# One ring of six PSUM banks with separately placed streams, and score passes of two attentions side by side in 32 rows each

**Profile.** The page is one execution under the profiler, slowest core; times in us unless marked ns, Lnnn a source line. Parts: engine busy times, 40 slices in busy tenths (PEclk is TensorE's granted clock), DMA queues, the critical chain, the costliest instruction groups (busy, mean ns, idle before and its releaser), DMA issues.

```text
span 821.8 us, 12623 instructions
## 1 busy us (share of the span) xinstructions
PE 679.1 (83%) x3950; PEld 418.6 (51%) x3950; DVE 391.8 (48%) x1251; ACT 453.8 (55%) x971; POOL 204.8 (25%) x234
## 2 busy tenths in 40 slices
PE   6886897989889789988898899888989967849860
PEld 3734342543544365446554655455447636839750
DVE  4416512761575266436633663475436624443325
ACT  2442874686487467746873687467746633325430
POOL 3002000203202220332142214221322334263330
PEclk8577799999989999999999999999999989778995
DMA  8400000000000611221122112211222427744949
GB/s 237 101 0 1 13 1 1 14 1 27 1 14 14 186 41 39 81 84 49 59 68 78 49 50 77 78 36 43 81 82 81 140 88 281 278 144 136 295 156 303
DMA packets 41905, 72.03 MB, mean 88 GB/s; under 512 B 7092, under 2 KB 27102, under 8 KB 41840
## 3 DMA queue, kind: packets, MB, share of 16 engines
q1 hardware_dynamic: 33184, 60.65, 24.2%
q0 software_dynamic: 4416, 8.48, 3.0%
q10 hardware_dynamic: 4240, 2.10, 0.9%
HBM read 60.03 MB, written 16.42 MB: 93 GB/s over the span
## 4 chain that ended last, share of the span: by engine, by line
PE 55%; issue 14%; ACT 13%; DVE 7%; DMA 6%; POOL 4%; SPq 2%; ACTq 0%; POOLq 0%; DVEq 0%
PE T L1162 10%; PE W L1222 7%; PE W L1227 6%; PE AC L1173 6%; PE Y L1184 5%; ACT W L594 5%; ACT te L601 4%; PE W L1133 3%; POOL Xs L522 3%; PE W L1088 3%; DMA fw<-fwd 2%; PE W L1090 2%; PE W L1089 2%; DVE nm L890 1%; PE W L1114 1%
## 5 line engine op out<-in xcount | busy, mean ns | idle before, releaser
L601 ACT ACTIVATE te<-T 128x1024 f32<-128x1024 f32 x128 | 131.7, 1029 | 88.8 <-PE T L1162 87.8
L1162 PE MATMUL T<-qk 64*128 64x512 f32 x768 | 129.8, 444 | 10.8 <-ACT te L601 10.7
L565 POOL DMA_INDIRECT Z<-ys,fr x72 | 74.5, 1035 | 194.1 <-DVE ys L1018 173.4
L655 ACT ACTIVATE hs<-W,fw 128x128 f32<-128x128 f32 x260 | 74.3, 371 | 78.4 <-PE W L1222 76.1
L594 ACT ACTIVATE W<-W,nm 128x512 f32<-128x512 f32 x128 | 85.4, 671 | 22.3 <-DVE nm L890 21.9
L1162 PEld LDWEIGHTS T<-qk 64*128 64x128 f32 x768 | 66.5, 194 | 55.3 <-issue 42.7
L522 POOL DMA_INDIRECT Xs<-rows,posu x64 | 62.7, 979 | 119.2 <-DVE posu L730 101.9
L890 DVE TENSOR_REDUCE nm<-W 128x1 f32<-128x512 f32 x128 | 82.4, 683 | 19.5 <-PE W L1121 19.1
L1222 PE MATMUL W<-fx,fw 128*128 128x128 f32 x520 | 72.4, 283 | 16.5 <-issue 8.0
L1222 PEld LDWEIGHTS W<-fx,fw 128*128 128x128 f32 x520 | 65.5, 195 | 29.6 <-issue 27.9
L588 ACT ACTIVATE xe<-W 128x512 f32<-128x512 f32 x128 | 69.1, 603 | 18.5 <-PE W L1133 17.7
(11 more groups left out here) (238 smaller groups left out, 974.4 us busy)
## 6 DMA issues: line engine op xcount, KB each, us to landing
fw<-fwd SPq DMA_DIRECT2D x65, 578.0 KB, 3.9
fr<-Xs SPq DMA_DIRECT2D x72, 65.0 KB, 2.0
fwd<-in_w SPq DMA_DIRECT2D x2, 2048.0 KB, 14.8
qk<-Z SPq DMA_DIRECT2D x8, 512.0 KB, 7.5
qk<-fwd SPq DMA_DIRECT2D x7, 578.0 KB, 8.7
xin<-in_xT SPq DMA_DIRECT2D x8, 256.0 KB, 2.6
out<-te ACTq DMA_DIRECT2D x8, 256.0 KB, 4.9
Z<-ys,fr POOLq DMA_INDIRECT x72, 3.7
```

The costliest lines, as they stand in the source:

```text
L565: g.indirect_dma_start(Z, bass.IndirectOffsetOnAxis(ap=fr[:, i % RBUF, P:P + 1].bitcast(U32), axis=0), ys[:, i % YBUF, :], None, bounds_ch ...
L601: a.activation(te[:, at:at + 2, :], T[:], ACT.Tanh, scale=0.5 * float(DK) ** -0.5).then_inc(te_ready, 1)
L655: ins = a.activation(hs[:, i % 2, f, :], W[:, slot(s), tile(f)], ACT.Relu, bias=weights_of(i)[:, FW_B1 + f:FW_B1 + f + 1])
L1162: ins = mm(T[:, r, :], kp[head, j, tile(t)], qp[head, j, :], start=part == 0, stop=part == 2)
```

**Starting point.**

- median of 3 runs: 823.93 us (821.41 to 824.67)
- the profiled execution: 823.65 us, span of the trace 821.8 us
- mean granted TensorE clock: 0.918 of full speed
- busy: PE / ACT / DVE / POOL: 679.1 / 453.8 / 391.8 / 204.8 us
- 380 to 460 us: PE / ACT / DVE / POOL of 80 us: 71.72 / 51.62 / 41.88 / 22.30 us

**Computes.**

```python
# 1. tokens: four attentions per image, q and k of width 8, v of width 64
_attn(q, k, v): softmax(einsum('blm', q, k) / sqrt(8)) @ v      # l, m = 512
ecg_out = attn(ecg w4, pcg w5, pcg w6) + alpha * attn(ecg w1, ecg w2, ecg w3)
pcg_out = attn(pcg w10, ecg w11, ecg w12) + gamma * attn(pcg w7, pcg w8, pcg w9)
h = concat([cls_tok, concat([ecg_out, pcg_out], -1)], 1)        # 513 tokens
# 2. heads: 8 heads, q and k of width 64, v = x (width 16), no softmax
x = layernorm(h)
attn = sigmoid(einsum('bhid,bhjd->bhij', (x @ Wq) / 8 + bias, x @ Wk))
h = h + attn @ v
# 3. experts: top 2 of 8, each 128 -> 512 -> relu -> 128, weighted by softmax shares
h = h + moe(layernorm(h), Wr, br, W1, b1, W2, b2)
```

**Change tried.** The two banks `T` go into the ring, which has six banks, and steps with two banks (`max`, `exp`, `tanh`) take an even place in it; an odd place that is skipped stays unused for that turn, and one semaphore count frees both banks. The keys are one array `kz` of 128 rows without masks: a score pass of attention a contracts over the 32 rows of a alone, and two passes, of two attentions, are issued one after the other into two banks. The 16 steps `max` of an image become 8, with one reduction on VectorE over both banks and two exponentials on ScalarE; `exp` has one exponential over both banks. GpSimd makes no masked copies. In the plan the projections (PROJ) are a stream apart from HEADS, the planned times of all streams (SPANS, LENGTH, LONG) and the shares of the expert tiles (SHARE) have other values, and `weave` takes a step only when the steps it needs (`needs`) have been taken. `S`, used in the setup, lies in `Y`. Renamings and waits that follow from this are left out of the diff.

```diff
--- before
+++ after
@@ -95,9 +93,9 @@
     return c
 
 
-RING, XRING, TRING = 4, 8, 8
+RING, XRING, TRING, OUTS = 6, 8, 8, 4
 HALVES, PAIRS = 2, H // 2
-W_SLOTS = {"k": 1, "q": 1, "v": 1, "max": 1, "shift": 1, "norm": 1, "exp": 2, "xT": 1, "tk": 1, "tq": 1, "qp": 1, "kp": 1,
+W_SLOTS = {"k": 1, "q": 1, "v": 1, "max": 2, "shift": 1, "norm": 1, "exp": 2, "tanh": 2, "xT": 1, "tk": 1, "tq": 1, "qp": 1, "kp": 1,
            "mix": 1, "yT": 1, "logits": 1, "rank": 1, "ft": 1, "fu": 1, "fy": 1}
...
@@ -114,34 +112,30 @@
     exp0 exp1 exp2 av0 av1 exp3 exp4 av2 av3 ot0 exp5 exp6 av4 av5 exp7 av6 av7 ot1 norm0 norm1 ln1 xT xp
 """
 FIRST_HALF = parse("""
-    k q v0 setup0 v1 max0 max1 max2 max3 max4 max5 max6 max7 setup1 max8 max9 max10 max11 max12 max13 max14
-    max15 setup2 neg shift setup3 qshift rcp setup4 setup5
+    k q v0 setup0 v1 max0 max1 max2 max3 setup1 max4 max5 max6 max7 setup2 neg shift setup3 rcp setup4 setup5
 """ + EXPS)
 TOKENS = parse("""
-    k q v0 v1 max0 max1 max2 max3 max4 max5 max6 max7 max8 max9 max10 max11 max12 max13 max14 max15 neg shift qshift rcp
+    k q v0 v1 max0 max1 max2 max3 max4 max5 max6 max7 neg shift rcp
 """ + EXPS)
+PROJ = parse("tk tq qp0 kp0 qp1 kp1 qp2 kp2 qp3 kp3")
 HEADS = parse("""
-    tk tq qp0 kp0 qp1 kp1 tanh0 tanh1 qp2 tanh2 av0 tanh3 kp2 tanh4 av1 tanh5 qp3 tanh6 av2 tanh7 kp3 tanh8 av3 at0 tanh9
-    tanh10 av4 tanh11 tanh12 av5 tanh13 tanh14 av6 tanh15 av7 at1
+    tanh0 tanh1 tanh2 use0 tanh3 tanh4 use1 tanh5 tanh6 use2 tanh7 tanh8 use3 at0 tanh9 tanh10 use4 tanh11 tanh12 use5
+    tanh13 tanh14 use6 tanh15 use7 at1
 """)
-HEADS = [("use" if k == "av" else k, i) for k, i in HEADS]
 ROUTE = parse("mix mid lnb yT logits topa topb topc topd rank pos")
 SCHED = parse("scha schb schc schd")
 CLASS = parse("cls0 clp0 cls1 cls2 clp2 cls3 clp3 cls4 cls5 clp5 cls6")
-LENGTH = {"k": 2.5, "q": 2.0, "v": 1.5, "max": 0.8, "neg": 2.5, "shift": 3.5, "qshift": 2.0, "rcp": 1.0, "exp": 1.8, "av": 1.2,
-          "ot": 0.0, "norm": 3.0, "ln1": 5.0, "xT": 3.0, "xp": 3.0, "tk": 0.7, "tq": 1.0, "qp": 1.0, "kp": 1.0, "tanh": 2.2,
-          "use": 1.1, "at": 1.0, "mix": 3.5, "mid": 5.0, "lnb": 4.0, "yT": 3.0, "logits": 4.0, "topa": 2.5, "topb": 2.5,
-          "topc": 2.5, "topd": 3.0, "rank": 2.0, "pos": 1.5, "scha": 1.5, "schb": 1.5, "schc": 1.5, "schd": 1.5, "cls": 3.0,
-          "clp": 1.0, "setup": 1.0, "ft": 1.0, "fu": 2.0, "fy": 2.0}
-LONG = {("v", 1): 3.0, ("max", 15): 2.5, ("av", 7): 3.0, ("use", 7): 1.5, ("kp", 1): 2.5}
-
-
-SHARE = [0, 6, 12, 18, 24, 33]
-
-
-LONG.update({("tanh", 2 * u + 2): 0.0 for u in range(7)})
-LONG.update({("av", 2 * u): 0.0 for u in range(4)})
-LONG.update({("use", u): 3.3 for u in range(7)})
+LENGTH = {'k': 2.5, 'q': 2.0, 'v': 3.6, 'max': 0.56, 'neg': 2.5, 'shift': 5.5, 'rcp': 0.9, 'exp': 1.8, 'av': 1.2, 'ot': 0.0,
+          'norm': 3.0, 'ln1': 5.0, 'xT': 3.0, 'xp': 2.55, 'tk': 1.01, 'tq': 0.85, 'qp': 0.7, 'kp': 1.0, 'tanh': 2.54, 'use':
+          3.3, 'at': 0.0, 'mix': 1.55, 'mid': 3.0, 'lnb': 4.0, 'yT': 2.55, 'logits': 4.0, 'topa': 2.5, 'topb': 2.5, 'topc':
+          5.0, 'topd': 2.84, 'rank': 2.0, 'pos': 1.5, 'scha': 1.5, 'schb': 1.27, 'schc': 1.5, 'schd': 1.5, 'cls': 4.2,
+          'clp': 1.21, 'setup': 1.88, 'ft': 2.69, 'fu': 2.2, 'fy': 4.2}
+LONG = {('v', 1): 3.0, ('max', 7): 4.0, ('av', 0): 0.0, ('av', 2): 0.0, ('av', 4): 0.0, ('av', 6): 0.2, ('av', 7): 3.0,
+        ('tanh', 2): 0.0, ('tanh', 4): 0.0, ('tanh', 8): 0.2, ('tanh', 10): 0.14, ('tanh', 12): 0.0, ('tanh', 14): 0.2,
+        ('kp', 1): 3.4, ('v', 2): 4.32, ('v', 7): 0.28, ('exp', 0): 3.3, ('exp', 2): 1.53, ('qp', 6): 9.92}
+SPANS = {'proj': (-0.036, 0.496), 'heads': (0.205, 1.029), 'tokens': (0.03, 0.972), 'route': (1.06, 1.619), 'experts':
+         (-0.04, 0.961), 'class': (-0.78, -0.041), 'last route': (0.127, 0.361), 'last gap': (-0.034, 0.529)}
+SHARE = [0, 6, 12, 18, 24, 36]
 
 
 def experts(first, end):
...
@@ -156,30 +150,65 @@
     return LONG.get(s[:2], LENGTH[s[0]])
 
 
+def needs(k, i, n):
+
+    if k == "tanh":
+        return [("kp", i // 8 * 2 + i % 2, n)]
+    if k in ("qp", "kp") and n > 0:
+        return [("tanh", i // 2 * 8 + 6 + i % 2, n - 1)]
+    if k == "tk":
+        return [("xp", 0, n)] + [("mix", 0, n - 2)] * (n > 1)
+    if k == "at" and n > 0:
+        return [("mix", 0, n - 1)]
+    if k == "mix":
+        return [("at", 1, n)]
+    if k == "cls" and i == 0:
+        return [("tq", 0, B - 1)]
+    if k == "cls" and i == 5:
+        return [("pos", 0, B - 2)]
+    if k == "mix" and n == B - 1:
+        return [("cls", 6, B)]
+    if k == "ft":
+        return [("schd", 0, min(b for b in range(B) if i < (NT if b == B - 1 else STAGES[b])))]
+    return []
+
+
 def weave(*streams):
 
-    timed = []
-    for k, (steps, n, start, end) in enumerate(streams):
-        total, at = sum(map(length, steps)), 0.0
+    queues = []
+    for steps, n, start, end in streams:
+        total, at, timed = sum(map(length, steps)), 0.0, []
         for s in steps:
-            timed.append((start + (end - start) * at / total, k, (*s, n)))
+            timed.append((start + (end - start) * at / total, (*s, n)))
             at += length(s)
-    return [s for _, _, s in sorted(timed, key=lambda x: x[:2])]
+        queues.append(timed)
+    out, done = [], set()
+    while any(queues):
+        free = [q for q in queues if q and all(x in done for x in needs(*q[0][1]))]
+        s = min(free, key=lambda q: q[0][0]).pop(0)[1]
+        out.append(s)
+        done.add(s)
+    return out
 
 
 def plan():
+
+    def span(kind, b):
+        start, end = SPANS[kind]
+        return b + start, b + end
 
     streams = [([(k, i) for k, i in FIRST_HALF], 0, -0.6, 0.0)]
     for b in range(B):
-        streams.append((HEADS, b, b + 0.0, b + 1.03))
+        streams.append((PROJ, b, *span("proj", b)))
+        streams.append((HEADS, b, *span("heads", b)))
         if b + 1 < B:
-            streams.append((TOKENS, b + 1, b + 0.03, b + 1.0))
-            streams.append((ROUTE + SCHED * (b > 0), b, b + 1.06, b + 1.7))
+            streams.append((TOKENS, b + 1, *span("tokens", b)))
+            streams.append((ROUTE + SCHED * (b > 0), b, *span("route", b)))
         if 3 <= b:
-            streams.append((experts(SHARE[b - 3], SHARE[b - 2]), B, b + 0.05, b + 1.0))
-    streams.append((CLASS, B, B - 0.9, B - 0.1))
-    streams.append((ROUTE + SCHED, B - 1, B + 0.05, B + 0.5))
-    streams.append((experts(SHARE[B - 3], PARTIAL), B, B + 0.0, B + 0.5))
+            streams.append((experts(SHARE[b - 3], SHARE[b - 2]), B, *span("experts", b)))
+    streams.append((CLASS, B, *span("class", B)))
+    streams.append((ROUTE + SCHED, B - 1, *span("last route", B)))
+    streams.append((experts(SHARE[B - 3], PARTIAL), B, *span("last gap", B)))
     streams.append((experts(PARTIAL, NT), B, B + 0.5, B + 1.5))
     return with_loads(weave(*streams)) + [("sum", b, B) for b in range(B + 1)]
...
@@ -223,18 +252,25 @@
 
 def places():
 
-    w, nw = {}, 0
+    first, ready, read, before = {}, {}, {}, {}
+    count, last, at = [0] * RING, [None] * RING, 0
     for s in PLAN:
-        w[s] = nw
-        nw += W_SLOTS.get(s[0], 0)
-    return w
-
-
-W_AT = places()
+        n = W_SLOTS.get(s[0], 0)
+        if n:
+            at += at % n
+            k = at % RING
+            count[k] += 1
+            first[s], ready[s], read[s], before[s] = k, len(ready) + 1, count[k], [x for x in last[k:k + n] if x]
+            last[k:k + n] = [(k, count[k])] * n
+            at += n
+    return first, ready, read, before
+
+
+W_SLOT, W_READY, W_READ, W_BEFORE = places()
 
 
 def slot(s, j=0):
-    return (W_AT[s] + j) % RING
+    return W_SLOT[s] + j
...
@@ -583,22 +616,24 @@
                 elif kind == "exp":
                     pair = n * LT * 2 + i
                     wait(act, xe_used, pair - XRING // 2 + 1)
-                    for k in range(2):
-                        wait_full(act, s, k)
-                        a.activation(xe[:, (2 * pair + k) % XRING, :], W[:, slot(s, k), :], ACT.Exp
-                                     ).then_inc(w_read[slot(s, k)], 1)
+                    at = 2 * pair % XRING
+                    wait_full(act, s)
+                    a.activation(xe[:, at:at + 2, :], W[:, slot(s):slot(s) + 2, :], ACT.Exp).then_inc(w_read[slot(s)], 1)
                 elif kind == "max":
-                    t, at = divmod(i, ATT)
-                    c0 = at * ROWS + SHIFT
-                    wait(act, max_ready, n * LT * ATT + i + 1)
-                    a.activation(W[:, slot(s), :], W[:, slot(s), :], ACT.Exp, bias=nm[:, t, c0:c0 + 1],
-                                 accum_out=den[:, t, at // 2, at % 2:at % 2 + 1]).then_inc(w_read[slot(s)], 1)
+                    t, k = divmod(i, 2)
+                    wait(act, max_ready, 2 * LT * n + i + 1)
+                    for r in range(2):
+                        c0 = (2 * k + r) * ROWS + SHIFT
```

(116 more changed lines are left out.)

5 lines of the change are left out of this document (1 added, 4 removed).

**After the run.** Run time went down by 3.4%.

The changed kernel takes 796.34 us (median of 4 runs, 794.52 to 797.76) against 824.3 us for the kernel before in the same runs (821.41 to 829.66): a ratio of 0.966, 95% interval 0.963 to 0.969, 28 us less. 782 us with a range of 758 to 808 had been forecast.

A forecast was written before the change was run, and what follows sets the result against it. The prediction took TensorE to bound the kernel wherever the change acts. From 823.9 us it took 38 us for score passes and 4 us for masked copies, giving 782 us, range 758 to 808.

The forecast's parts named there:

- The kernel is bound by TensorE in the middle: Middle of the kernel: TensorE limits wherever the change acts, busy 71.72 of 80 us at a granted clock of 0.98.
- The score passes in 32 rows overlap like the head logits: TensorE's score passes: 101.8 us become 43, so 58 go, 51 on the path; a quarter becomes waits, leaving -38 us.
- The first image's masked copies go whole: Start of the kernel: four masked copies, 1.04 us each, lie ahead of the first score pass and vanish, -4 us.
- Merged exponentials save ScalarE 11 us: ScalarE's exponentials: 128 x 0.603 - 64 x 1.029 = 11 us saved, off the path, so not in the sum.
- Ring of six: Head logits: three pairs of banks remove TensorE's 10.7 us wait on ScalarE; blocking of other steps possible, so nothing counted.
- The strongest way to the other side: Six-bank ring acts as three, head logits queue, over 10 us per image become waits, ending at 832 us; slower: 0.05.
- The tail of the experts, after the last image, stays: Expert tiles after the last image: claimed unchanged, with no gain counted.

**Why the prediction came out as it did.**

The forecast of 782 us was 14 us too low, inside its range. The direction was right; that the number came so near is partly luck. The row part (score passes in 32 rows) and the masked copies, which the whole forecast gain of 42 us rested on, gave some 11 us, and some 16 us came from a stretch that was said to stay as it was.

**The kernel is bound by TensorE in the middle: right, but not by its time alone.** TensorE was busy 215.43 of 240 us before at a granted clock of 0.99, and 221.67 of 240 after at 0.90.

**The score passes in 32 rows overlap like the head logits, 128 pairs at 0.34 us, a gain of 58 us of TensorE's time, 38 us of the end: the mechanism was right, the term was mis-sized, and this is the step that failed first.** The passes fell from 101.8 to 72 us, not to 43. Two things are in the 29 us between. The price was that of the head logits, whose pairs come in threes (six matmuls in 0.97 us); a pair that stands alone takes 0.50 us at full clock, and 0.70 us over 128 rows. Weighted with the granted clock, slice by slice of 1 us, the passes would take 54 us at full speed, an estimate from the trace: that is 11 of the 29 us. The other 18 us are half clock: in every image of the middle TensorE's granted clock falls to 0.5 for some 17 us, beginning where the maxima are made and TensorE waits for ScalarE between the pairs. Putting 128 rows and masked copies back in the changed kernel costs 11 us (796.34 to 807.27), so row part and copies, forecast at 38 + 4 us, are worth 11. The forecast let a quarter of the saving turn into waits for other engines and nothing into the clock.

In the middle nothing is gained. From the fifth image's first matmul to the last image's, three images take 245.4 us before (288.3 to 533.7) and 245.5 us after (277.7 to 523.2), 81.8 us each. TensorE's busy time weighted with the granted clock, summed over slices of 1 us, is an estimate of its work at full speed: 72.5 us an image before, 68.1 after, and 70.8 in the changed kernel with 128 rows. So the work shrank by 4.4 us an image, of which the row part is 2.6, where 58/8 = 7.3 had been reckoned; and the busy time itself, at the clock that was granted, rose from 73.6 to 75.3 us an image. The clock took back all that the work gave. Why the two lengths agree so closely no run explains: in the changed kernel with 128 rows, too, an image takes 82.1 us, at a clock of 0.94, so a second limit near 82 us is not excluded, though once the clock is back at 1.00 TensorE is busy 48.44 of the 49.8 us that are left of an image.

In both orders the row part lowers the clock. In the kernel before, the row part alone took it from 0.99 to 0.87 and made the kernel slower, 843.54 us against 822.82; in the changed kernel, with 128 rows throughout, it rose from 0.90 to 0.94. That few rows do so without any overlap was shown once: with the maxima in 32 rows but the passes of a pair one after the other, the clock was 0.89 against 0.93 with 128 rows, and the time 806.77 us against 800.55. Not all of the fall is the rows: ring, pairs and order with 128 rows had already brought it from 0.99 to 0.94. Where the row part's gain does remain is ahead of the middle: against the same kernel with 128 rows, the third image starts at 134.4 us instead of 140.4 and the fifth at 277.7 instead of 287.1.

The Trainium skill, "TensorE: Matmul & The Clock Gate", Part 1, says that throttling is the default state and that activity releases it, with two states of 1.2 and 2.4 GHz. The trace agrees with the two levels: every 4 us slice here is at 0.50, at 1.00 or between them where it holds a change. The Trainium skill says in Part 3 of the same page that matmuls at different tile positions of the array run concurrently; here the transposed passes agree, two of them in 0.44 us (28.4/64) where two over 128 rows took 0.71 (45.4/64).

**The first image's masked copies go whole, -4 us: wrong.** The copies did go, but the first score pass starts at 16.33 us before and at 16.12 us after. In the kernel before they ran from 12.20 to 16.23 us beside the value projections and the setup, which the first pass stands behind in the plan, so 0.2 us came of 4 (0.5 counted from the first matmul, which started 0.28 us later after).

**Merged exponentials save ScalarE 11 us, off the path: off the path, yes.** The size came from count times mean, 128 x 0.603, where neighbouring ones overlap; busy time fell from 69.1 to 63.5 us, 5.6 us.

**Ring of six: 10.7 us of waits of the head logits counted as nothing, since a pair of banks that is taken for long blocks other steps: right in the wait, lucky in the sum.** TensorE's wait there stayed at 10.8 us, now for the exponentials of the maxima, which hold their pair, and its wait before the maxima rose from 17.2 to 28.4 us. Ring, pairs and merged exponentials in the old order made the kernel 28 us slower (851.6 us). The strongest way to the other side that the forecast named, a six-bank ring that acts as three, comes true in its sign without the new order, at 28 us and not 50. Its mechanism, head logits that queue, is not what cost it: TensorE's wait before them was 11.1 us there, hardly more than 10.8, and of the 4.1 us by which an image got longer 2.5 were busy time at a lower clock (0.95 against 0.99) and 1.7 idle. The forecast did not see that the order would be worth 44 us to this ring; the two nearly cancel up to the last image, which with 128 rows starts at 533.3 us against 533.7 before.

**"The tail of the experts, after the last image, stays": wrong, the second step that failed.** The stretch behind the first matmul of the last image went from 288.1 to 271.4 us, 16.7 of the 28 us gained, the larger part of the outcome. Its main cause is four values in the plan: how many expert tiles stand ahead of the end of the last image (36 in place of 33), and when the class tokens, the last routing and the remaining tiles come. Taking them back in the changed kernel costs 14.4 us (810.74 us); put alone into the kernel before they give 7.8 us (815.03 against 822.86). What they buy is idle time of TensorE: behind that matmul it stood idle 69.7 us before and 54.4 us after, 59.1 with the values alone in the kernel before and 65.4 with them taken back. The largest piece is the wait for the first token rows that a DMA reads back behind the routing of the last image: 9.11 and 9.22 us with the old values, 3.52 and 2.99 with the new ones. Two more stalls, of 6.92 us for the routing of the class tokens and 7.80 us for expert weights, are gone in the changed kernel too. The values stood in the diff, and the trace of the kernel before, where TensorE was busy 65.98 of 80 us from 620 us on and then 74.76 of 122, would have shown where to look. Which of the four matters most is open, since they were only moved together.

So the 28 us are some 11 from the row part, gained in the first four images, and some 16 from the last image and the gap behind it. The middle, where the change was meant to act and where TensorE's work did shrink by some 6%, gave nothing.

**What to carry to other kernels.**

Before a saving of TensorE's time is put on the end, look at the granted clock of the stretch it comes from: passes in 32 rows, in a stretch where TensorE waits for ScalarE in between, ran into 0.5 of full speed and gave all of it back. Take the price of a pair from pairs that stand as the new ones will: three in a row took 0.32 us each, one alone 0.50. Cut the trace at a fixed landmark (the same matmul of each image), so that each part of the span has its own gain. And read every number in a schedule as a change of its own: four of them were worth 8 us in the old kernel and 14 in the new one, the new matmuls 11.

**What was not expected of the hardware.**

With order, copies, instruction count and columns the same and no overlap in either, matmuls over 32 rows instead of 128 lowered the granted clock from 0.93 to 0.89 over 240 us; in the kernel before, the row part took it from 0.99 to 0.87 and turned 20 us less of score passes into 20.7 us more of the whole. In the kernel before, TensorE was busy 17.88 of 22 us while it made the maxima (380 to 402 us) and kept a clock of 1.00; with 32 rows it was busy 18.93 of 22 us in the same part of the work and the clock was 0.75. Part of that busy time is the half clock itself, so a busy TensorE in the profile does not tell that its clock is safe.
